# Distances of ids: folded on 18 partitions, stored, and loaded replicated into eight buffers

## What was changed

Before, each round loads its ids as int16 on all 128 partitions, and ScalarE makes distances of them, three rounds ahead of use, in four buffers. Now only rounds 0 and 1 do so. All 18 rows of ids are also loaded once on 18 partitions, one instruction of ScalarE makes distances of all of them, they are stored in DRAM, and each later round loads its row of distances replicated over 128 partitions into one of eight buffers, which VectorE reads directly. Loads at the start change their order: the ids of the gathers come after the first constants, the id rows, the first replicated row and the first table, and the constants are split in three. The work on alpha comes one round earlier (round 4), without a wait behind each of its four instructions; that on the dense columns goes from round 6 to 8, that on the weights from round 13 to 11. The products of a tile go to other slots of the ring.

```diff
-AHEAD = 3
-CUT_ROUND, DENSE_ROUND, W_ROUND, W1_ROUND = 5, 6, 6, 13
+DENSE_ROUND, W_ROUND, W1_ROUND = 8, 6, 11
 M_ROUND, MC_ROUND, E_ROUND = W_ROUND + 3, W_ROUND + 5, 12
-NRAW = 4
+NRAW = 2
+NIDS = 8
 X_ROUND = 9
-NIDS = 4
 NHOT = 8
 
 MASK_STEP = 2
 FIRST_STEP = MASK_STEP + 2
 SECOND_STEP = FIRST_STEP + 2
 THIRD_STEP = SECOND_STEP + 2
-CUT_STEP = THIRD_STEP + 4
-DENSE_STEP = CUT_STEP + 1
-WEIGHTS_STEP = DENSE_STEP + 2
+DENSE_STEP = THIRD_STEP + 1
+WEIGHTS_STEP = DENSE_STEP + 1
 DENSE_K = 6 * D
 VECTORS = {"w3": N2 // P, "b1": N1 // P, "b2": N2 // P, "hv": 2, "w": 2 * D, "alpha": FP // 8 * K}
 
...
+    of_round = np.zeros((P, 1), np.float32)
+    of_round[0:NR, 0] = [-(TABLE_ROWS[i] - 1) / 2 for _, i in ROUNDS]
...
-        ids_b = words(9, 0, NIDS * HB // 2).bitcast(F16).rearrange("p (r n) -> p r n", r=NIDS)
+        ids_ring = words(9, 0, NIDS // 2 * HB // 2).bitcast(F16).rearrange("p (r n) -> p r n", r=NIDS // 2)
+
+        def ids_b(r):
+
+            k = r % NIDS
+            return ids_more[:, k] if k < NIDS // 2 else ids_ring[:, k - NIDS // 2]
+
+        id_rows = words(6, n_chunks * D, HB // 2)[0:NR].bitcast(I16)
+        id_distances = words(7, n_cut + 2 * P + 3 * 2 * P, HB // 2)[0:NR].bitcast(F16)
...
+        distances = nc.dram_tensor("distances", (NR, HB), F16, kind="Internal").ap()
...
-                at = XRING + (2 * t + s // 2 + PRODS - 1) % PRODS
+                at = XRING + (2 * t + s // 2) % PRODS
...
             def fetch_ids(r):
-                if r >= NRAW:
-
-                    sp.wait_ge(ids_cut, r - NRAW + 1)
-                sp.dma_start(ids_raw[:, r % NRAW], small_ids[r:r + 1].broadcast_to([P, HB])).then_inc(ids_loaded[r % NRAW], 16)
-
-            sp.dma_start(ids_all[:].rearrange("p c s -> p (c s)"), ids).then_inc(ids_here, 16)
-            first = first_chunk[SMALL[FIRST_SPLIT]] * D
-            sp.dma_start(small_in[:, 0:first], small_tables[:, 0:first]).then_inc(table_loaded, 16)
+                if r >= NIDS:
+
+                    sp.wait_ge(hot_ready, HOTS_BEFORE[r - NIDS + 1])
+                sp.dma_start(ids_b(r), distances[r:r + 1].broadcast_to([P, HB])).then_inc(ids_loaded[r % NIDS], 16)
+
             sp.dma_start(const[:, 0:n_early], consts[:, 0:n_early]).then_inc(const_loaded, 16)
-            fetch_ids(0)
-            sp.dma_start(small_in[:, first:], small_tables[:, first:]).then_inc(tables_loaded, 16)
-            for r in range(1, NRAW):
+            sp.dma_start(id_rows, small_ids).then_inc(rows_loaded, 16)
+            for r in range(NRAW):
+                sp.dma_start(ids_b(NIDS - NRAW + r).bitcast(I16), small_ids[r:r + 1].broadcast_to([P, HB])).then_inc(raw_loaded[r], 16)
+                if r == 0:
+                    first = first_chunk[SMALL[FIRST_SPLIT]] * D
+                    sp.dma_start(small_in[:, 0:first], small_tables[:, 0:first]).then_inc(table_loaded, 16)
+                    sp.dma_start(ids_all[:].rearrange("p c s -> p (c s)"), ids).then_inc(ids_here, 16)
+                    sp.dma_start(small_in[:, first:], small_tables[:, first:]).then_inc(tables_loaded, 16)
+            sp.wait_ge(rows_folded, 1)
+            sp.dma_start(distances, id_distances).then_inc(distances_kept, 16)
+            sp.dma_start(vectors[:], vectors_in).then_inc(vectors_loaded, 16)
+            sp.dma_start(const[:, n_early:n_sel], consts[:, n_early:n_sel]).then_inc(late_loaded, 16)
+            sp.wait_ge(distances_kept, 16)
+            for r in range(NRAW, NIDS - NRAW):
                 fetch_ids(r)
-            sp.dma_start(const[:, n_early:], consts[:, n_early:]).then_inc(late_loaded, 16)
-            sp.dma_start(vectors[:], vectors_in).then_inc(vectors_loaded, 16)
+            sp.wait_ge(ids_cut, NRAW)
+            for r in range(NIDS - NRAW, NIDS):
+                fetch_ids(r)
             sp.dma_start(dense_raw, dense_in).then_inc(dense_loaded, 16)
+            sp.dma_start(const[:, n_sel:], consts[:, n_sel:]).then_inc(sel_loaded, 16)
             sp.dma_start(w1z.rearrange("p z n -> p (z n)"), weights_in[:, 0:2 * N1]).then_inc(weights_loaded, 16)
             sp.dma_start(w1d_raw, w1d_in).then_inc(w1d_loaded, 16)
-            for r in range(NRAW, NR):
+            for r in range(NIDS, NR):
                 fetch_ids(r)
...
-                dve.wait_ge(ids_cut, r + 1)
+                if r < NRAW:
+                    dve.wait_ge(ids_cut, r + 1)
+                else:
+                    dve.wait_ge(ids_loaded[r % NIDS], 16 * (r // NIDS + (r % NIDS >= NRAW)))
...
             def cut_ids(r):
-                act.wait_ge(ids_loaded[r % NRAW], 16 * (r // NRAW + 1))
-                if r >= NIDS:
-
-                    act.wait_ge(hot_ready, HOTS_BEFORE[r - NIDS + 1])
+                act.wait_ge(raw_loaded[r], 16)
                 which = CHUNKS_OF[ROUNDS[r][1]] - 4
-                nc.scalar.activation(ids_b[:, r % NIDS], ids_raw[:, r % NRAW], ACT.Abs, bias=middle[:, which:which + 1]).then_inc(ids_cut, 1)
+                nc.scalar.activation(ids_b(r), ids_b(NIDS - NRAW + r).bitcast(I16), ACT.Abs, bias=middle[:, which:which + 1]).then_inc(ids_cut, 1)
+
+            def fold_rows():
+                act.wait_ge(const_loaded, 16)
+                act.wait_ge(rows_loaded, 16)
+                nc.scalar.activation(id_distances, id_rows, ACT.Abs, bias=of_round[0:NR]).then_inc(rows_folded, 1)
 
...
                 for z in range(2):
-                    step(nc.vector.tensor_tensor(
+                    nc.vector.tensor_tensor(
                         w_diag[:, z], w_rows[:, z].unsqueeze(1).broadcast_to([P, 8, D]),
-                        block_mask.unsqueeze(2).broadcast_to([P, 8, D]), ALU.mult))
+                        block_mask.unsqueeze(2).broadcast_to([P, 8, D]), ALU.mult).then_inc(alpha_cut_done, 1)
                 for side, mask in enumerate((below, above)):
-                    step(nc.vector.tensor_tensor(
+                    nc.vector.tensor_tensor(
                         alpha_cut[:, side], alpha_rows[:].unsqueeze(3).broadcast_to([P, G, K, D]),
-                        mask.unsqueeze(2).broadcast_to([P, G, K, D]), ALU.mult))
-                assert done[0] == CUT_STEP
+                        mask.unsqueeze(2).broadcast_to([P, G, K, D]), ALU.mult).then_inc(alpha_cut_done, 1)
+
+            def w1z_low():
+
+                dve.wait_ge(split_act, 2)
+                nc.vector.tensor_tensor(w1z_lo[:], w1z, w1z_hi[:].bitcast(F32), ALU.subtract).then_inc(w1z_split, 1)
 
...
-                if r == CUT_ROUND:
+                if r == W_ROUND - 2:
                     cut_alpha()
                 if r == DENSE_ROUND:
                     dense_low()
                 if r == W1_ROUND:
                     split_weights()
+                    w1z_low()
                 if r == E_ROUND + 1:
                     e_low(0)
...
+            fold_rows()
             table_high(0)
+            table_middle(0)
             cut_ids(0)
-            table_middle(0)
-            nc.scalar.activation(combine_b[:], const_view("combine"), ACT.Copy).then_inc(bf16_ready, 1)
             table_high(1)
             cut_ids(1)
             table_middle(1)
-            cut_ids(2)
+            nc.scalar.activation(combine_b[:], const_view("combine"), ACT.Copy).then_inc(bf16_ready, 1)
...
-                if r + AHEAD < NR:
-                    cut_ids(r + AHEAD)
                 if r == DENSE_ROUND - 1:
                     split_dense()
                 if r == M_ROUND + 1:
-                    act.wait_ge(late_loaded, 16)
+                    act.wait_ge(sel_loaded, 16)
```

More of the change, by code:

```diff
@@ L126, in constants @@
                 combine[(i * PARTS + part) * D + d, D * i + d] = 1.0
-    early = {"rows4": rows[4], "rows5": rows[5], "half_rows": half_rows, "middle": middle, "sign": sign, "combine": combine}
+    early = {"rows4": rows[4], "rows5": rows[5], "half_rows": half_rows, "middle": middle, "of_round": of_round, "sign": sign, "combine": combine}
     late = {"ident": ident, "below": below, "above": above, "slot": slot, "block": block, "sel": sel}
@@ L132, in interaction_tower @@
 def interaction_tower(nc, ids, small_ids, tables, small_tables, x_slots, dense_in, w1d_in, weights_in, vectors_in, consts,
-                      const_at, n_early, out):
+                      const_at, n_early, n_sel, out):
     G = FP // 8
@@ L165, in interaction_tower @@
         middle = const_view("middle")
+        of_round = const_view("of_round")
         sign = const_view("sign")
@@ L196, in interaction_tower @@
         ids_all = sb("ids_all", [P, NT * BT, TABLES], I32)
-        ids_raw = sb("ids_raw", [P, NRAW, HB], I16)
+        ids_more = sb("ids_more", [P, NIDS // 2, HB], F16)
         small_parts = sb("small_parts", [ROWS, n_chunks, PARTS, D], BF16)
@@ L243, in interaction_tower @@
         dense_loaded = sem("dense_loaded")
-        ids_loaded = [sem(f"ids_loaded{i}") for i in range(NRAW)]
+        raw_loaded = [sem(f"raw_loaded{i}") for i in range(NRAW)]
```

(22 more changed lines are left out.)

## What the kernel has to compute

```python
e = jnp.stack([tbl_0[ids[:, 0]], ..., tbl_15[ids[:, 15]]], axis=1)
A = jnp.repeat(x0, s, axis=1)                       # xl is e, x0 is r_x0
Bm = jnp.repeat(xl, f, axis=2).reshape(b, s * f, d)
out = jnp.einsum('bnh,bnd,nk,khd,kd->bkh', A, Bm, alpha, w, hv[..., 0])
h = jnp.concatenate([z, dense_ctx], axis=1)
h = jnp.maximum(h @ W_top1 + b_top1, 0.0)
h = jnp.maximum(h @ W_top2 + b_top2, 0.0)
y = h @ W_top3
```

## The kernel as it stood

| what | value |
|---|---|
| median of 3 runs | 208.09 us (207.98 to 209.83) |
| profiled execution, its own time | 209.89 us |
| its span in the trace | 208.1 us |
| TensorE matmul busy | 178.5 us (86%) |
| VectorE busy | 151.6 us (73%) |
| ScalarE busy | 89.1 us (43%) |
| GpSimd busy | 115.7 us (56%) |
| granted TensorE clock, 10 to 20, 20 to 30, 30 to 40, 40 to 50 us | 1.00, 0.83, 0.78, 0.88 |

### Profiler output for the unedited kernel

One profiled execution on the slowest core, in us unless ns is written; L12 is line 12 of the kernel. 1 busy time (PEld: TensorE's weight loads), 2 busy tenths in 40 slices (PEclk: granted clock), 3 DMA queues, 4 the chain that ended last, 5 costly groups with the idle time before them and its releaser, 6 DMA issues.

```text
span 208.1 us, 4026 instructions
## 1 busy us (share of the span) xinstructions
PE 178.5 (86%) x1640; PEld 115.3 (55%) x1640; DVE 151.6 (73%) x175; ACT 89.1 (43%) x189; POOL 115.7 (56%) x117
## 2 busy tenths in 40 slices
PE   0284695899994988497999999999999999999993
PEld 0142352356552744144667767676777767767792
DVE  2496399835866579899987879879879879896030
ACT  3681889449898174121323323233313322323221
POOL 6777778877877877777777777777700000000000
PEclk9999699599998599889999999999999999999999
DMA  4999577493979993539888496498491000000000
GB/s 102 378 253 286 124 274 252 109 209 89 273 242 292 322 273 78 202 121 268 247 270 187 172 318 162 170 318 235 132 295 39 0 0 3 0 3 0 0 3 2
DMA packets 11062, 34.88 MB, mean 168 GB/s; under 512 B 2916, under 2 KB 4964, under 8 KB 7876
## 3 DMA queue, kind: packets, MB, share of 16 engines
q1 hardware_dynamic: 7424, 33.69, 53.3%
q0 software_dynamic: 3584, 0.92, 4.4%
q10 hardware_dynamic: 36, 0.01, 0.0%
HBM read 34.60 MB, written 0.01 MB: 166 GB/s over the span
## 4 chain that ended last, share of the span: by engine, by line
PE 51%; DVE 1%; ACT 0%; issue 0%
PE z_banks L881 16%; PE shared L919 12%; PE shared L909 9%; PE shared L905 3%; PE turned L863 2%; PE shared L962 2%; PE shared L929 1%; PE turned L851 1%; PE turned L864 1%; PE turned L951 1%; PE turned L867 1%; DVE ring L471 1%; PE turned L868 1%; PE turned L939 0%; DVE h L531 0%; ACT alpha_slot L670 0%
## 5 line engine op out<-in xcount | busy, mean ns | idle before, releaser
L360 POOL DMA_INDIRECT emb<-in_tbl,ids_all x112 | 114.3, 1020 | 35.0 <-issue 33.8
L471 DVE TENSOR_TENSOR ring<-ring,turned 128x2048 f32<-128x2048 f32 x40 | 89.3, 2281 | 5.5 <-issue 5.3
L761 PE MATMUL z_banks<-ring,small_parts 125*96 125x512 bf16 x164 | 48.0, 428 | 18.5 <-DVE ring L404 12.1
L881 PE MATMUL z_banks<-ring,m_all 128*32 128x256 f32 x640 | 44.2, 395 | 3.9 <-DVE ring L471 3.9
L404 DVE TENSOR_SCALAR ring<-ring,const 125x1024 bf16<-125x1024 f16 x82 | 35.6, 490 | 7.6 <-PE z_banks L761 6.9
L761 PEld LDWEIGHTS z_banks<-ring,small_parts 125*96 125x96 bf16 x164 | 19.8, 133 | 37.2 <-DVE small_parts L392 10.0
L881 PEld LDWEIGHTS z_banks<-ring,m_all 128*32 128x32 f32 x640 | 17.0, 111 | 20.5 <-DVE ring L471 6.1
L572 ACT ACTIVATE looked_t<-z_banks 96x512 bf16<-96x512 f32 x36 | 21.2, 591 | 12.8 <-PE z_banks L761 12.5
L919 PE MATMUL shared<-h,w 128*128 128x256 f32 x112 | 26.5, 381 | 0.0
L542 ACT ACTIVATE ring<-ids_raw,const 128x1024 f16<-128x1024 int16 x18 | 20.6, 1144 | 7.3 <-DMA ids_raw<-in_small_ids 7.2
L660 ACT ACTIVATE h<-shared,vectors 128x256 f32<-128x256 f32 x28 | 11.7, 471 | 27.1 <-PE shared L909 27.1
(11 more groups left out here) (78 smaller groups left out, 178.9 us busy)
## 6 DMA issues: line engine op xcount, KB each, us to landing
ring<-in_x SPq DMA_DIRECT2D x24, 1024.0 KB, 5.8
ids_raw<-in_small_ids SPq DMA_DIRECT2D x18, 256.0 KB, 5.4
emb<-in_tbl,ids_all POOLq DMA_INDIRECT x112
const<-in_consts SPq DMA_DIRECT2D x1, 852.0 KB, 9.1
ring<-in_dense SPq DMA_DIRECT2D x1, 768.0 KB, 11.9
ring<-in_small SPq DMA_DIRECT2D x1, 576.0 KB, 5.2
ring<-in_weights SPq DMA_DIRECT2D x1, 512.0 KB, 12.9
w<-in_weights SPq DMA_DIRECT2D x1, 512.0 KB, 7.6
```

The lines of the kernel that those rows point to most:

```text
L360: pool.indirect_dma_start(emb[:, c, D * s:D * (s + 1)], None, tables[s], bass.IndirectOffsetOnAxis(ids_all[:, c, s:s + 1], 0)).then_inc(ga ...
L471: nc.vector.tensor_tensor(product_of(t, s), x, emb_slots[s].unsqueeze(1).broadcast_to([P, HALF, TB]), ALU.mult).then_inc(prod_ready, 1)
L761: last = mm(z_ps[part][0:2 * PARTS * D, :], small_parts[:, at:at + 2].rearrange("p i j d -> p (i j d)"), hot[0:ROWS, n % NHOT, 512 * part: ...
L881: last = mm(z_ps[i][32 * q:32 * (q + 1), 0:TB], m_all[:, s, n], x[:, n], start=s == A0, stop=s == C0, tile_position=(0, 32 * q))
```

## Timing with the edit

The edit saved 2.8% of the run time.

| what | before | after |
|---|---|---|
| median of 20 runs each | 208.11 us (205.76 to 209.94) | 204.82 us (200.55 to 207.62) |
| ratio after to before | | 0.9716 (95% interval 0.9677 to 0.9755) |
| profiled execution, its own time | 209.89 us | 206.53 us |
| its span in the trace | 208.1 us | 204.7 us |
| tile 0's first product starts | 78.42 us | 67.08 us |

The kernel became faster by 2.8%. The kernel after's 20 times fall into two groups, nine from 200.6 to 203.1 us and eleven from 204.1 to 207.6 us; the ratio is formed from the first group and the like runs of the kernel before, while both profiles are of executions from the upper part of their ranges, so the traces are compared with each other and not with the medians.

A forecast was written before the change was run, and what follows sets the result against it. The prediction took TensorE, waiting for others in the lookups, to bound the end: 4.4, 2.6 and about 1 us sum to 8.0 us, less 1 us given back, giving 201.0 us, range 196.5 to 206.0.

The forecast's parts named there:

- the fold that waited for its ids: In the lookups at 16.5 us, ScalarE's fold waited 4.23 us for ids and TensorE idled 4.44 us; removing this wins 4.4 us.
- It matters less as work than as waiting in order: In the lookups, ScalarE's 18 folds, 20.6 us in all, were said to cost more by waiting in order than as work.
- half of two waits, 2.6 us, for the moved setup work: In the lookups, TensorE idled 2.35 us at alpha work and 2.80 us at tile 0's spread; half was taken as won.
- 1 us won at the start: The first fold waited 2.95 us for its ids; with tables and ids reordered, about 1 us is won.
- 1 us given back: Taken off the gain for lookup rounds where TensorE's own work or ScalarE's copies bind next: 1 us.
- 2 us of delay and 7 us of gain still fit: The last gather starts at 150.20 us and is needed at 168.68 us, so later gathers and earlier tiles fit.
- The strongest way to the other side: Store and reload queue behind tables and constants, round 2 stalls 6 us or more, gathers' delay adds: about 211 us; slower 0.05.

## Looking back

### Why the prediction was right, and where it was wrong

The prediction was 201.0 us, 3.4% less than before. Measured were 204.82 us as the median and a ratio of 0.9716, 2.8% less. Direction and size were right. In the profiled executions, though, both sides of the sum were too small: the lookups gave 11.3 us where 7.0 were forecast, and the tiles behind them took 7.9 us longer where nothing was forecast. That the two partly made up for each other was luck.

**The main cause.** ScalarE works in its program's order. In the kernel before it made 18 folds (an instruction that turns 1024 replicated ids into distances) of 1.14 us, one a round, in front of the copies that TensorE waits for to go on. With 16 of them gone, and the ids loaded well ahead, the lookups end 11.3 us earlier (tile 0's first product at 67.08 us instead of 78.42 us). Two experiments price the parts. With the 16 folds put back as idle work, in the kernel after with the gathers' ids loaded first, that product comes 4.9 us later, and the kernel takes 205.42 us instead of 200.04 us (ratios to before of 0.9912 and 0.9696, with intervals that do not meet). With the folds kept and only two loads of ids moved ahead in the kernel before, the product comes 3.6 us earlier.

**Right: the fold that waited for its ids.** The prediction counted 4.4 us for a fold that sat 4.23 us on ids stuck behind other loads, with TensorE idle behind it. With only the loads of two rounds' ids moved ahead in the kernel before, that wait went, the lookups ended 3.6 us earlier, and the ratio was 0.9815 (0.9749 to 0.9882). The term was of the right kind and a little too large.

**Wrong: "It matters less as work than as waiting in order".** The sum had no term for the folds' own work. ScalarE was busy for only about 7 of 10 us in the lookups, but a mean share does not show that each fold stands between two copies. In the traces the work was worth 4.9 us, the wait 3.6 us; the intervals of the ratios do not tell the two apart, but nothing shows that the work mattered less.

**Wrong: half of two waits, 2.6 us, for the moved setup work.** The wait for alpha is still there (2.17 us against 2.35 us), only at 26 us instead of 33 us. The wait for tile 0's spread went, but VectorE now waits 1.93 us for the weights at 51 us, and TensorE 1.68 us for one-hots behind it. With only these rounds moved in the kernel before, the ratio was 1.0154 (1.0102 to 1.0207).

**Wrong: 1 us won at the start.** The first look-up starts at 9.45 us, 0.58 us later than before (8.87 us). ScalarE's fold of round 0 starts at 7.57 us instead of 6.40 us, since it now stands behind work on the first table that waits for VectorE, and VectorE's first instruction waits for the ids of the gathers, which land at 6.16 us instead of 2.8 us. Loading these ids first does not help: the first look-up then starts at 9.54 us, since the first table is there for ScalarE only at 6.57 us.

Together the lookups gave 11.3 us where 8.0 were summed and 1 us given back. 3.6 us (loads alone) and 4.9 us (folds alone) make 8.5 us. The traces split the 11.3 us another way: between its first look-up and tile 0's first product TensorE stands idle 4.4 us instead of 12.4 us, 8.0 us less; its 384 multiplications there take 53.2 us instead of 57.2 us in sum, at a mean granted clock of 0.97 instead of 0.88; and the later start takes 0.6 us back. The prediction had no term for the clock. With the two loads moved alone these multiplications still take 57.5 us, and with the folds put back 53.8 us, so neither of the two parts explains the faster clock; what does was not taken apart.

**Wrong, and the larger miss in the profiled execution: "2 us of delay and 7 us of gain still fit".** The prediction compared the start of the last gather with the last tile's transposes only, and took the delay for 2 us. The last gather starts 7.8 us later: 3.4 us because the ids are loaded fifth (first gather at 6.43 us instead of 3.03 us), 4.4 us because the gathers are longer in sum (118.7 us busy instead of 114.3 us). The last tile still fits. Tile 6, the last but one, does not: its last gather is issued at 140.03 us and lands 7.94 us later, under a load of x (the DMA engines are busy for 0.86 of 143 to 148 us), while TensorE is ready at 143.8 us. TensorE waits 4.22 us; in the last microsecond of the wait the granted clock is 0.50, and from 148 to 154 us it is 0.50 to 0.57. The Trainium skill's page "TensorE: Matmul & The Clock Gate" (What's actually happening) says that an idle TensorE drops to 1.2 GHz; the trace agrees, with a granted clock of 1.00 before the wait and 0.50 at its end. From tile 6's transposes to the end it takes 61.3 us (204.7 - 143.36) with the wait and 54.4 us (197.7 - 143.32) in the kernel that loads the gathers' ids first: 7.0 us lost, of which 4.22 us are the wait and most of the rest the clock (the eight matmuls behind it 3.41 us instead of 1.73 us, the next sixteen 1.74 us instead of 1.00 us).

A landing of 7.94 us is long. In the profiles of two other runs, with only the setup work moved in the kernel before and with one table's gathers left out, the median gather landed 3.6 and 4.5 us after its issue. By an estimate from these, tile 6's last would have landed at 143.6 to 144.5 us, about when TensorE was ready; so the late issue and the slow landing were probably both needed.

With the gathers' ids loaded first the kernel took 200.04 us (199.05 to 200.62). Its ratio of 0.9696 cannot be told from 0.9716 within the intervals; what is shown is that the wait and the lower clock go when the gathers start 3.4 us earlier. The 7.0 us are not lost in each execution: the kernel after itself comes down to 200.55 us. Its shorter executions have spans of 198.7 to 201.2 us; if their lookups end at 67.1 us too, 131.6 to 134.1 us are left for the tiles, 1 to 3.5 us more than the 130.6 us with the ids first. That is an estimate, since no such execution was profiled. The longer times do go with late gathers: 204 us or more took 11 of the 20 executions of the kernel after; nine of ten with the gathers started 3.8 us later still (first gather at 10.19 us, median 206.60 us); none of four with the ids first, and none of four with one table's gathers left out. That other causes lengthen some of them is not excluded.

The strongest way to the other side, a stall of round 2 for the store and reload, did not come: the store is issued at 5.48 us, the first reload at 8.40 us, and TensorE has no wait above 1 us between 9.45 and 24 us.

### What to carry to other kernels

Short work on an engine that runs in order is priced by what stands behind it: ask which engine waits for the next instruction, not how busy this one is. When a stage is made shorter, compare every later tile's deadline with its supply, not the last one's alone: a supply that is paced by another engine (here one gather each 1.25 us) keeps its pace while the deadlines move forward, and the time from issue to landing belongs to it. A load that starts such a chain belongs early in the queue when the chain's slack is short.

### What the runs showed of the hardware

GpSimd's indirect gathers stretch under some of VectorE's instructions. From the timeline of the kernel after, four of GpSimd's gathers and the VectorE instructions in question (start us, us, engine, line, operation, tiles, count [idle before <-releaser]):

```profile
23.07 2.88 DVE L457 TENSOR_TENSOR ring<-vectors,const 128x1280 f32<-128x1280 f32 x2
...
23.28 3.59 POOL L387 DMA_INDIRECT emb<-in_tbl,ids_all  x1 [0.30 <-issue]
...
40.52 2.28 DVE L470 TENSOR_TENSOR dense_t<-ring,dense_t 16x2048 fp32r<-16x2048 f32 x1 [2.28 <-ACT dense_t L640]
...
40.64 2.98 POOL L387 DMA_INDIRECT emb<-in_tbl,ids_all  x1 [0.30 <-issue]
...
52.23 1.23 DVE L464 TENSOR_TENSOR w1z_lo<-ring,w1z_hi 128x1024 fp32r<-128x1024 f32 x1 [0.28 <-ACT w1z_hi L667]
...
52.31 2.05 POOL L387 DMA_INDIRECT emb<-in_tbl,ids_all  x1 [0.30 <-issue]
...
67.56 0.94 POOL L387 DMA_INDIRECT emb<-in_tbl,ids_all  x1 [0.30 <-issue]
```

The gather issued at 23.28 us ends at 26.87 us, 0.92 us after VectorE's pair (23.07 + 2.88 = 25.95 us). The one at 40.64 us takes 2.98 us and ends 0.82 us after VectorE's; the one at 52.31 us takes 2.05 us and ends 0.90 us after it. An undisturbed gather takes 0.94 us, also the one at 67.56 us under tile 0's product, which reads one input from SBUF and one from PSUM. So, as the times read, these gathers did their work only when VectorE's instruction with two inputs from SBUF was over. The Trainium skill's page "SBUF — State Buffer" (Who interferes with whom) says that such an instruction contends with a GpSimd instruction that reads SBUF; the trace agrees, with 3.59 us against 0.94 us. Before, the two long alpha instructions had a wait between them, and the gathers beside them took 1.09 and 1.22 us; that the missing wait is what made the difference was not tried. The instruction on the dense columns stretched a gather in the kernel before too, to 2.61 us.

One fold of 1024 columns takes ScalarE 1.15 us over 18 partitions and 1.13 us over 128: the number of partitions made no difference here. The columns did: its copies of 512 columns took 0.59 us, and one of 2048 columns 1.90 us.
